# Both blocks of an octet's weighted products, run together after the third score of the next octet

## The chip, the cores and the metric

The kernel runs on one core of a Trainium2 chip. A core has a matrix engine (PE, TensorE), a vector engine (DVE), a scalar engine (ACT), a general one (POOL) and a queue engine for transfers (SP). They run side by side, each its own program in order, and wait for each other on semaphores. The time is device microseconds (us) of one execution.

## What is computed

Two layers on x (8 batches, 128 tokens, 256 channels): a gated long convolution, a quantised MLP, a cross attention with 16 heads of width 8, and a mixture of experts. The change touches only the attention:

```python
dot = jnp.einsum('bhdt,bhds->bhts', q, k) / math.sqrt(HEAD_DIM)
mask = target_mask[:, :, :, None] * source_mask[:, :, None, :]
dot = mask * dot - (1.0 - mask) * NEG
amap = jax.nn.softmax(dot, axis=-1) * mask
out = jnp.einsum('bhts,bhds->bhdt', amap, v)
```

## The kernel before

The attention runs over 16 octets (`NO`), each 8 heads of one batch; octets 2b and 2b+1 are batch b. For each octet o, PE does this:

- `max_pair(o, p)`, p = 0 to 3 (line 1292): the products of query and key once, four matmuls a pair, into banks 0 and 1 or 2 and 3. DVE's `maximum` (line 982, a reduction over 1024 columns) takes each row's maximum and frees the banks. These run two octets ahead: octet o of the program holds the pairs of octet o+2 (`ahead`).
- `add_max(o)` (lines 1314 and 1318): the maxima are added to the queries, in a bank that ACT copies to `Q2` (line 488).
- `score(o, i)`, i = 0 to 7 (line 1331): the scores of one head, two matmuls of 32 rows, into a whole bank. ACT's `exp_head` (line 482) takes the exponential of that bank into `PR`, 128x512 each.
- `weigh(o, a)`, a = 0 and 1 (line 1346): the weighted products of four heads, over 128 rows and 32 columns each; it needs the exponentials of scores 4a to 4a+3. Each call is 8 matmuls, which the trace shows as 16 instructions. The result gathers in bank 6, and DVE's `take_ov` (line 989) copies it out after the two octets of a batch.

Scores and `add_max` share three banks (4, 5 and 7) in turn, nine uses in each octet, in the order score 0 to 4, `add_max` of the next octet, score 5 to 7. `bank_free` makes each use wait until ACT has read the use three before it. So score 2 of an octet waits for the exponential of score 7 of the octet before it, score 5 for that of score 3.

After `take_ov`, SP carries each of the first six batches through DRAM and back, POOL adds it to X (lines 698 to 700), and DVE copies the transposed rows (line 1039), on which `logits(0)` (line 1413, in octet 15) and the experts wait. Octet 14 has PE's `turn_early` in place of pairs, and ACT's `take_parts` (line 496) stands ahead of the exponential of its score 3.

Of the kernel before, what the change touches and what calls it, by code (L numbers as in the profile page):

```python
# [21 lines left out]
NO = 2 * B  # L22
# [4 lines left out]
def flamingo_program(nc, x, ctx, ctxT, mask, maskT, kpad, skip, gains, kern, biasq, wqkvT, bqk, bv,  # L27
# [5 lines left out]
    with stack:  # L33
# [149 lines left out]
        def need(eng, name, n):  # L183

            if not (isinstance(n, int) and n <= 0):
                eng.wait_ge(S[name], n)
# [966 lines left out]
        def _(pe):  # L1153
# [85 lines left out]
            def stay_warm(bank, n):  # L1239

                for _ in range(n):
                    mm(PS[:, bank, :], identb[:, :], kq[:, :, :].rearrange("p k f -> p (k f)"), start=True, stop=True)  # L1242
# [39 lines left out]
            def max_pair(o, p):  # L1282

                j, b2, a0 = places(o)
                a = a0 + p // 2
                if o % 4 == 0 and p == 0:
                    pe.wait_ge(q_in[j], 48)
                need(pe, "s_used", 4 * o + p - 1)
                for half in range(2):
                    for g in (2 * (p % 2), 2 * (p % 2) + 1):  # L1290
                        rows = slice(32 * g, 32 * g + RQ)
                        last = mm(PS[:, g, half * L:(half + 1) * L], QS[j][rows, a, b2, half * 128:(half + 1) * 128],  # L1292
                                  KS[j][rows, a, b2, :], start=True, stop=True)
                last.then_inc(S["s_ps"], 1)

            def bank_free(use):

                octet, at = (use - 3 - 1) // 9, (use - 3 - 1) % 9
                if use < 3:
                    pe.wait_ge(S["q_done"], 4)  # L1300
                elif at == 5 and octet == NO - 1:
                    pe.wait_ge(S["p_done"], 8 * octet + 3)
                elif use == 3 or at == 5:
                    pe.wait_ge(S["q2_done"], octet + 2)
                else:
                    pe.wait_ge(S["p_done"], 8 * octet + at + (1 if at < 5 else 0))

            def add_max(o):

                j, b2, a0 = places(o)  # L1310
                bank = turn_bank(use_of_max(o))
                pe.wait_ge(S["nm_done"], 2 * o + 2)
                bank_free(use_of_max(o))
                mm(PS[:, bank, :], identr[:, :], QS[j][:, a0:a0 + 2, b2, :], start=True, stop=False, skip_group_check=True)
                for a in range(2):
                    for half in range(2):
                        c = a * L + half * 128
                        last = mm(PS[:, bank, c:c + 128], NM[:, o % 2, a, half, :], identr[:, :], start=False, stop=(a + half == 2), skip_group_check=True)
                last.then_inc(S["aux_ps"], 1)

            def score(o, i):

                j, b2, a0 = places(o)
                a, g = i // 4, i % 4
                if i == 0:
                    pe.wait_ge(S["q2_done"], o + 1)
                bank = turn_bank(use_of_score(o, i))
                bank_free(use_of_score(o, i))
                rows = slice(32 * g, 32 * g + RQ)
                for k in range(2):  # L1330
                    last = mm(PS[:, bank, k * L:(k + 1) * L], KS[j][rows, a0 + a, b2, k * 128:(k + 1) * 128],  # L1331
                              Q2[rows, o % 2, a, :], start=True, stop=True)
                last.then_inc(S["e_ps"], 1)

            def weigh(o, a):

                b, first = o // 2, o % 2 == 0
                if first and a == 0:
                    pe.wait_ge(S["vz_done"], 2 * b + 2)
                    pe.wait_ge(S["vz_zero"], 6)  # L1340
                    need(pe, "ov_done", b)
                pe.wait_ge(S["p_done"], 8 * o + 4 * a + 4)
                c = slice((o % 2) * L, (o % 2 + 1) * L)
                for k in range(2):
                    for g in range(4):
                        last = mm(PS[32 * g:32 * g + 32, 6, c], VZ[b % 2][:, k, g, 2 * (o % 2) + a, :], PR[o % 2][4 * a + g][:, k * L:(k + 1) * L],  # L1346
                                  start=(first and a == 0 and k == 0), stop=(not first and a == 1 and k == 1), skip_group_check=True)
                last.then_inc(S["pv_done"], 1)
# [19 lines left out]
            def octet(o, between=()):  # L1368

                def ahead(p):  # L1370
                    if o + 2 < NO:
                        max_pair(o + 2, p)
                    elif p < len(between):
                        between[p]()

                score(o, 0)
                score(o, 1)
                ahead(0)
                score(o, 2)
                if o > 0:  # L1380
                    weigh(o - 1, 1)
                else:
                    stay_warm(6, 4)
                score(o, 3)
                ahead(1)
                score(o, 4)
                if o + 1 < NO:
                    add_max(o + 1)
                score(o, 5)
                ahead(2)  # L1390
                score(o, 6)
                ahead(3)
                score(o, 7)
                weigh(o, 0)

            for o in range(NO - 2):
                octet(o)
# [11 lines left out]
            def logits(t):  # L1409
                pe.wait_ge(S["xt_done"], 2 * t + 1)  # L1410
                for b in range(4 * t, 4 * t + 4):
                    for k in range(2):
                        last = mm(PS[:, 2, (b % 4) * (NE + 1):(b % 4 + 1) * (NE + 1)], XT[:, k, b, :], rt[:, k, :], start=(k == 0), stop=(k == 1))
                last.then_inc(S["l_ps"], 1)
# [55 lines left out]
            def turn_early(k):  # L1470
                pe.wait_ge(S["s_used"], 4 * NO)
                turn_x([(k, b, place(4 * k + b)) for b in range(4)], k == 1)

            octet(NO - 2, (lambda: None, lambda: None, lambda: turn_early(0), lambda: turn_early(1)))
            pe.wait_ge(S["router_in"], 32)
            octet(NO - 1, (lambda: None, lambda: logits(0)))
            weigh(NO - 1, 1)
            pe.wait_ge(S["cbt_zero"], 3)
            pe.wait_ge(S["xtl_done"], 1)
# [123 lines left out]
```

## Time and profile before

| | us |
|---|---|
| median of 3 runs | 380.58 |
| lowest and highest run | 378.11, 380.94 |
| the profiled execution, its own time | 380.58 |
| its span in the trace | 378.7 |
| busy in the span: PE | 353.2 (93%) |
| DVE | 277.6 (73%) |
| ACT | 170.0 (45%) |
| POOL | 143.3 (38%) |

The time is the span and 1.9 us around it. A share of the span is an average over stages: the octets run from about 130 to 222 us of it, and only what bounds that stage says what a change there is worth. Times in the rows below are us from the start of the span.

### The profile page before, as it was taken

How to read it: one execution, taken by the hardware profiler on the slowest of the kernel's cores; microseconds unless marked ns; L12 is line 12 of the kernel's file. 1: busy time of each engine (PE TensorE's matmuls, PEld its weight loads, DVE VectorE, ACT ScalarE, POOL GpSimd, SP SyncE). 2: the span in 40 equal slices, each digit the busy share in tenths (PEclk: the TensorE clock that was granted, in tenths of full speed). 3: DMA queues.
4: the chain of work that ended last, by engine and by line, in shares of the span. 5: the costliest groups of instructions: out<-in, count | busy, mean ns of one | idle time of the engine just before them, and what ended most of it. 6: DMA issues, size and time to landing. Idle time of an engine off the chain costs nothing.

```text
span 378.7 us, 6555 instructions
## 1 busy us (share of the span) xinstructions
PE 353.2 (93%) x2390; PEld 243.9 (64%) x2390; DVE 277.6 (73%) x437; ACT 170.0 (45%) x310; POOL 143.3 (38%) x163
## 2 busy tenths in 40 slices
PE   6999999958679999999999999989999999999993
PEld 4644444724223566666666657968888888888863
DVE  3979899887956989999999898764445554545445
ACT  2600001765023289888888663534433432443320
POOL 1586696730316301235566378203301310330100
PEclk9699999987988999999999989999999999999998
DMA  7815322280024401121113401014331442252003
GB/s 271 284 32 162 81 64 97 95 323 2 29 86 175 172 2 33 41 60 51 45 51 100 124 1 43 2 46 121 103 118 64 138 144 75 81 157 75 20 0 111
DMA packets 24976, 34.82 MB, mean 92 GB/s; under 512 B 5210, under 2 KB 14946, under 8 KB 24820
## 3 DMA queue, kind: packets, MB, share of 16 engines
q1 hardware_dynamic: 23940, 33.92, 28.3%
q10 hardware_dynamic: 1008, 0.54, 0.5%
q8 instruction: 17, 0.28, 0.3%
q14 instruction: 11, 0.09, 0.1%
HBM read 25.26 MB, written 2.89 MB: 74 GB/s over the span
## 4 chain that ended last, share of the span: by engine, by line
PE 72%; DVE 17%; DMA 4%; issue 2%; ACT 2%; SPq 1%; POOL 1%; DVEq 0%; POOLq 0%; ACTq 0%
PE PS L1443 7%; PE PS L1444 7%; PE PS L1445 7%; PE PS L1346 5%; PE PS L1331 5%; PE PS L1191 4%; PE PS L1462 4%; PE PS L1461 4%; PE PS L1292 4%; PE PS L1460 4%; PE PS L1192 4%; PE PS L1195 4%; PE PS L1242 3%; DVE bst L772 2%; DVE negm L982 2%
## 5 line engine op out<-in xcount | busy, mean ns | idle before, releaser
L982 DVE TENSOR_REDUCE negm<-PS 128x4 f32<-128x1024 f32 x64 | 75.3, 1217 | 6.7 <-PE PS L1292 6.7
L707 POOL TENSOR_TENSOR KS<-C,QS 128x768 fp32r<-128x768 f32 x17 | 31.8, 1870 | 94.8 <-ACT QS L535 94.6
L552 ACT ACTIVATE QS<-osb 128x512 fp32r<-128x512 f32 x33 | 20.8, 632 | 72.8 <-DVE osb L1095 72.8
L1087 DVE TENSOR_TENSOR KVP<-KVP,PS 128x512 f32<-128x512 f32 x33 | 22.7, 687 | 38.9 <-PE PS L1445 36.5
L1443 PE MATMUL PS<-HI,QS 128*128 128x512 f32 x128 | 50.4, 394 | 0.3 <-DVE osb L1095 0.3
L1444 PE MATMUL PS<-LO,QS 128*128 128x512 f32 x128 | 50.2, 392 | 0.0
L1445 PE MATMUL PS<-HI,KS 128*128 128x512 f32 x128 | 49.8, 389 | 0.0
L1102 DVE TENSOR_TENSOR KS<-osb,QS 128x512 fp32r<-128x512 f32 x33 | 23.7, 718 | 22.4 <-ACT QS L552 22.3
L482 ACT ACTIVATE KVP<-PS 128x512 f32<-128x512 f32 x64 | 34.0, 600 | 8.4 <-PE PS L1331 7.6
L1460 PE MATMUL PS<-QS 128*128 128x256 f32 x128 | 36.4, 284 | 0.0
L1461 PE MATMUL PS<-KS,QS 128*128 128x256 f32 x128 | 36.2, 283 | 0.0
L1462 PE MATMUL PS<-QS,KS 128*128 128x256 f32 x128 | 36.2, 283 | 0.0
L1292 PE MATMUL PS<-KS,QS 32*128 32x256 f32 x256 | 34.8, 305 | 0.8 <-DVE negm L982 0.8
L1331 PE MATMUL PS<-Q,KS 32*128 32x256 f32 x256 | 34.4, 323 | 0.9 <-ACT KVP L482 0.7
L610 POOL TENSOR_TENSOR KVP<-VT,VA 128x1024 f32<-128x1024 f32 x15 | 31.8, 2126 | 7.8 <-PE PS L1195 7.8
L1242 PE MATMUL PS<-kq,identb 128*128 128x512 bf16 x118 | 31.7, 415 | 2.5 <-DVE X L926 2.3
L1331 PEld LDWEIGHTS PS<-Q,KS 32*128 32x128 f32 x256 | 22.7, 183 | 15.8 <-issue 6.9
L1292 PEld LDWEIGHTS PS<-KS,QS 32*128 32x128 f32 x256 | 25.2, 183 | 4.6 <-DVE negm L982 2.8
L1443 PEld LDWEIGHTS PS<-HI,QS 128*128 128x128 f32 x128 | 24.1, 189 | 5.5 <-issue 1.2
L1445 PEld LDWEIGHTS PS<-HI,KS 128*128 128x128 f32 x128 | 24.0, 188 | 5.3
L1444 PEld LDWEIGHTS PS<-LO,QS 128*128 128x128 f32 x128 | 24.1, 189 | 4.0
L1460 PEld LDWEIGHTS PS<-QS 128*128 128x128 f32 x128 | 24.4, 191 | 1.9 <-issue 0.8
(217 smaller groups left out, 686.1 us busy)
## 6 DMA issues: line engine op xcount, KB each, us to landing
C<-wpack_in SPq DMA_DIRECT2D x12, 384.0 KB, 3.7
KVP<-cb_dram SPq DMA_DIRECT2D x32, 128.0 KB, 3.0
KS<-KVP SPq DMA_DIRECT2D x12, 256.0 KB, 2.8
T<-kpad_in SPq DMA_DIRECT2D x16, 128.0 KB, 3.1
QS<-HI SPq DMA_DIRECT2D x8, 256.0 KB, 2.5
C<-wpack_in SPq DMA_DIRECT2D x4, 448.0 KB, 3.8
od_dram<-T SPq DMA_DIRECT2D x12, 128.0 KB
X<-x_in SPq DMA_DIRECT2D x2, 512.0 KB, 5.4
```

The lines of the kernel that those rows point to most:

```text
L482: act.activation(PR[o % 2][i], PS[:, turn_bank(use_of_score(o, i)), :], ACT.Exp).then_inc(S["p_done"], 1)
L610: pool.tensor_tensor(o, v, c, ALU.mult).then_inc(S["kv_done"], 1)
L982: dve.tensor_reduce(negm[:, o % 2, p // 2, g:g + 2, :], banks(g, 2).rearrange("p (g h s) -> p g h s", g=2, h=2), AX.X, ALU.max, negate=Tru ...
L1242: mm(PS[:, bank, :], identb[:, :], kq[:, :, :].rearrange("p k f -> p (k f)"), start=True, stop=True)
L1292: last = mm(PS[:, g, half * L:(half + 1) * L], QS[j][rows, a, b2, half * 128:(half + 1) * 128], KS[j][rows, a, b2, :], start=True, stop=True)
L1331: last = mm(PS[:, bank, k * L:(k + 1) * L], KS[j][rows, a0 + a, b2, k * 128:(k + 1) * 128], Q2[rows, o % 2, a, :], start=True, stop=True)
L1443: mm(o, WHI[r][:, c], xh[:, k, :, :], start=(k == 0), stop=False)
L1444: mm(o, WHI[r][:, c], xl[:, k, :, :], start=False, stop=False)
L1445: last = mm(o, WLO[r][:, c], xh[:, k, :, :], start=False, stop=(k == 1))
L1460: mm(o, HHI[m % 2][:, c], WHI[r][:, 512:768], start=False, stop=False, skip_group_check=True)
L1461: mm(o, HHI[m % 2][:, c], WLO[r][:, 512:768], start=False, stop=False, skip_group_check=True)
L1462: last = mm(o, HLO[m % 2][:, c], WHI[r][:, 512:768], start=False, stop=False, skip_group_check=True)
```

## The change

`weigh(o, 0)` stood at the end of octet o, after its score 7. It now stands in octet o+1 after score 2, right ahead of `weigh(o, 1)`, which stood there already. For the last octet both stand behind it, as before. No instruction is added or removed, and the programs of DVE, ACT, POOL and SP are the same row for row.

```diff
@@ -1378,6 +1378,7 @@
                 ahead(0)
                 score(o, 2)
                 if o > 0:
+                    weigh(o - 1, 0)
                     weigh(o - 1, 1)
                 else:
                     stay_warm(6, 4)
@@ -1391,7 +1392,6 @@
                 score(o, 6)
                 ahead(3)
                 score(o, 7)
-                weigh(o, 0)
 
             for o in range(NO - 2):
                 octet(o)
@@ -1474,6 +1474,7 @@
             octet(NO - 2, (lambda: None, lambda: None, lambda: turn_early(0), lambda: turn_early(1)))
             pe.wait_ge(S["router_in"], 32)
             octet(NO - 1, (lambda: None, lambda: logits(0)))
+            weigh(NO - 1, 0)
             weigh(NO - 1, 1)
```

The first place is PE's program from the end of octet 1 to the middle of octet 2. A row of line 1331 that waits and the one behind it are one score, the four of line 1292 are a pair, and the eight of line 1346 are one `weigh`; `p_done` counts ACT's exponentials. Before:

```order
L1346 MATMUL PS<-KVP,CT 32x256 [waits p_done]
L1346 MATMUL PS<-KVP,CT 32x256 x7
L1331 MATMUL PS<-Q,KS 128x256 [waits p_done,q2_done]
L1331 MATMUL PS<-Q,KS 128x256
L1331 MATMUL PS<-Q,KS 128x256 [waits p_done]
L1331 MATMUL PS<-Q,KS 128x256
L1292 MATMUL PS<-KS,QS 128x256 [waits s_used,q_in1]
L1292 MATMUL PS<-KS,QS 128x256 x3
L1331 MATMUL PS<-Q,KS 128x256 [waits p_done]
L1331 MATMUL PS<-Q,KS 128x256
L1346 MATMUL PS<-KVP,CT 32x256 [waits p_done]
L1346 MATMUL PS<-KVP,CT 32x256 x7
```

After the change, the same stretch of PE's program:

```order
L1331 MATMUL PS<-Q,KS 128x256 [waits p_done,q2_done]
L1331 MATMUL PS<-Q,KS 128x256
L1331 MATMUL PS<-Q,KS 128x256 [waits p_done]
L1331 MATMUL PS<-Q,KS 128x256
L1292 MATMUL PS<-KS,QS 128x256 [waits s_used,q_in1]
L1292 MATMUL PS<-KS,QS 128x256 x3
L1331 MATMUL PS<-Q,KS 128x256 [waits p_done]
L1331 MATMUL PS<-Q,KS 128x256
L1346 MATMUL PS<-KVP,CT 32x256 [waits p_done]
L1346 MATMUL PS<-KVP,CT 32x256 x7
L1346 MATMUL PS<-KVP,CT 32x256 [waits p_done]
L1346 MATMUL PS<-KVP,CT 32x256 x7
```

The first `weigh` moved behind scores 0 to 2 and the pair between them, and stands against the second one. The order of all else is kept.

The second place is PE's program from score 7 of octet 14 to the end of octet 15, where line 1413 is `logits(0)`. Before:

```order
L1331 MATMUL PS<-Q,KS 128x256 x2
L1346 MATMUL PS<-osb,OT 32x256 x8
L1331 MATMUL PS<-Q,KS 128x256 x6
L1346 MATMUL PS<-CG,OT 32x256 x3
L1346 MATMUL PS<-XN,OT 32x256
L1346 MATMUL PS<-CG,OT 32x256 x3
L1346 MATMUL PS<-XN,OT 32x256
L1331 MATMUL PS<-Q,KS 128x256 x2
L1413 MATMUL PS<-rt,VT 128x9 x8
L1331 MATMUL PS<-Q,KS 128x256 x8
L1346 MATMUL PS<-KVP,OT 32x256 x16
```

After the change:

```order
L1331 MATMUL PS<-Q,KS 128x256 x8
L1346 MATMUL PS<-osb,OT 32x256 x8
L1346 MATMUL PS<-CG,OT 32x256 x3
L1346 MATMUL PS<-XN,OT 32x256
L1346 MATMUL PS<-CG,OT 32x256 x3
L1346 MATMUL PS<-XN,OT 32x256
L1331 MATMUL PS<-Q,KS 128x256 x2
L1413 MATMUL PS<-rt,VT 128x9 x8
L1331 MATMUL PS<-Q,KS 128x256 x8
L1346 MATMUL PS<-KVP,OT 32x256 x16
```

The block of octet 14 moved in the same way; the 16 matmuls of the last octet, at the end, stay where they were.

## Rows read from the trace of the kernel before

**Rows 1.** The page: the chain that ended last, by engine.

```profile
PE 72%; DVE 17%; DMA 4%; issue 2%; ACT 2%; SPq 1%; POOL 1%; DVEq 0%; POOLq 0%; ACTq 0%
```

**Rows 2.** Busy time by stretch; columns stand in the first row.

```profile
core 0: us, PE busy (x) PEld busy (x) DVE busy (x) ACT busy (x) POOL busy (x), PEclk, DMA share, GB/s
156.60:167.40 10.80, 10.80 (x140) 7.27 (x140) 10.05 (x11) 9.33 (x19) 2.90 (x9) 1.00 0.18 53
167.40:178.30 10.90, 10.90 (x143) 7.38 (x144) 10.46 (x12) 9.44 (x19) 6.16 (x12) 1.00 0.18 53
214.10:222.70 8.60, 7.76 (x77) 4.55 (x74) 8.10 (x14) 4.45 (x10) 5.57 (x7) 0.80 0.21 63
```

**Rows 3.** Timeline of PE, octets 5 to 7: start, duration, instructions.

```profile
161.91 1.07 PE L1346 MATMUL PS<-KVP,CT 128*32 128x256 f32 x16
162.16 0.83 PE L1346 MATMUL PS<-KVP,CT 128*32 128x256 f32 x12
162.37 0.61 PE L1346 MATMUL PS<-KVP,CT 128*32 128x256 f32 x8
162.59 0.40 PE L1346 MATMUL PS<-KVP,CT 128*32 128x256 f32 x4
162.92 0.52 PE L1331 MATMUL PS<-Q,KS 32*128 32x256 f32 x6
...
172.79 1.07 PE L1346 MATMUL PS<-KVP,OT 128*32 128x256 f32 x16
```

**Rows 4.** Timeline of PE's weight loads: scores 0 and 3 of octet 6.

```profile
162.91 0.32 PEld L1331 LDWEIGHTS PS<-Q,KS 32*128 32x128 f32 x6 [0.41 <-issue]
164.58 0.18 PEld L1331 LDWEIGHTS PS<-Q,KS 32*128 32x128 f32 x1 [0.41 <-ACT osb L482]
```

**Rows 5.** Timeline of ACT, octet 6 from score 3, and what follows.

```profile
165.12 0.60 ACT L482 ACTIVATE osb<-PS 128x512 f32<-128x512 f32 x1
165.62 0.59 ACT L482 ACTIVATE CG<-PS 128x512 f32<-128x512 f32 x1
166.18 0.60 ACT L488 ACTIVATE Q<-PS 128x512 fp32r<-128x512 f32 x1
166.68 1.08 ACT L482 ACTIVATE CG<-PS 128x512 f32<-128x512 f32 x2
167.63 0.62 ACT L482 ACTIVATE XN<-PS 128x512 f32<-128x512 f32 x1
168.93 2.76 ACT L482 ACTIVATE KVP<-PS 128x512 f32<-128x512 f32 x5 [0.67 <-PE PS L1331]
```

**Rows 6.** Timeline of DVE, octet 6.

```profile
164.86 0.68 DVE L989 COPY T<-PS 128x512 f32<-128x512 f32 x1
165.46 1.22 DVE L982 TENSOR_REDUCE negm<-PS 128x4 f32<-128x1024 f32 x1
166.85 2.36 DVE L982 TENSOR_REDUCE negm<-PS 128x4 f32<-128x1024 f32 x2 [0.17 <-PE PS L1292]
```

**Rows 7.** Timeline of ACT, octets 0, 1 and 12.

```profile
135.09 0.62 ACT L482 ACTIVATE XN<-PS 128x512 f32<-128x512 f32 x1
...
137.98 0.60 ACT L482 ACTIVATE KVP<-PS 128x512 f32<-128x512 f32 x1
...
198.17 0.60 ACT L482 ACTIVATE osb<-PS 128x512 f32<-128x512 f32 x1
```

**Rows 8.** Timeline of ACT, octet 14.

```profile
208.82 0.85 ACT L496 ACTIVATE T<-PS,side 128x256 f32<-128x256 f32 x2
209.53 0.63 ACT L482 ACTIVATE osb<-PS 128x512 f32<-128x512 f32 x1
...
212.78 0.60 ACT L482 ACTIVATE XN<-PS 128x512 f32<-128x512 f32 x1 [0.42 <-PE PS L1331]
```

**Rows 9.** Timeline of PE, octets 14 and 15.

```profile
210.21 0.50 PE L1331 MATMUL PS<-Q,KS 32*128 32x256 f32 x2 [0.25 <-ACT osb L482]
...
212.24 0.50 PE L1331 MATMUL PS<-Q,KS 32*128 32x256 f32 x2
212.67 1.07 PE L1346 MATMUL PS<-osb,OT 128*32 128x256 f32 x16
...
215.77 1.95 PE L1413 MATMUL PS<-rt,VT 128*128 128x9 f32 x16 [0.16 <-DVE VT L1039]
...
219.37 3.45 PE L1346 MATMUL PS<-KVP,OT 128*32 128x256 f32 x32
```

**Rows 10.** Timeline of DVE, octets 12 to 15.

```profile
197.91 0.68 DVE L989 COPY T<-PS 128x512 f32<-128x512 f32 x1
...
214.51 1.21 DVE L1039 COPY VT<-PS 128x1024 f32<-128x1024 f32 x1
...
217.83 0.20 DVE L1046 COPY LG<-PS 128x36 f32<-128x36 f32 x1
```

## The prediction

> **What bounds the kernel now.** I began with the chain on the page: PE holds 72% of it [rows 1]. That is a mean, so I went to the stretches of two octets each. In the octets PE is busy for the whole of them, 10.80 of 10.80 us and 10.90 of 10.90; DVE has 10.05 and 10.46, ACT 9.33 and 9.44 [rows 2]. Three engines are within 15% of each other, and PE is the one that never pauses. Whoever shortens PE alone can win some 0.3 us an octet before DVE binds; whoever makes PE or ACT wait loses at once. One octet is 5.44 us: the block at 161.91 to that at 172.79 is two [rows 3].
>
> Next the timeline, for how the engines hand over. A `weigh` comes in four waves of four instructions, 0.215 us apart (162.16, 162.37, 162.59), and the first weight load of the score behind it is at 162.91, 1.00 us after the block's start at 161.91 [rows 3, 4]. ACT works through octet 6 from score 3 without a gap: exponentials at 165.12, 165.62, the copy of Q2 at 166.18, then 166.68, one more, and 167.63, which ends at 168.25 [rows 5]. Then it waits 0.67 us, since PE is in the `weigh` that this change moves, and score 0 comes only after it.
>
> **What the change does, part by part.**
>
> *Removed: the block between score 7 and score 0.* ACT gets scores 0 and 1 earlier, by up to 1 us. Alone that would be good.
>
> *Added: the block in the middle.* It stands behind score 2, and score 2 waits for a bank that only the exponential of the last octet's score 7 frees. The second half of the pair needs that exponential too. So the whole pair, both halves, starts after ACT has finished score 7, and score 3 starts after the pair. From score 3 to score 7 ACT has six things to do in a row. That is a loop, and its length is a floor under the octet:
>
> - start of the exponential of score 3 to the end of that of score 7: 168.25 - 165.12 = 3.13 us [rows 5];
> - ACT's end to the score that waited for it: 209.53 + 0.63 = 210.16 to 210.21, 0.05 us [rows 8, 9];
> - a score that starts on an idle or differently used array, up to the `weigh` behind it: 212.24 to 212.67, 0.43 us [rows 9];
> - the pair: one block and its exit is 1.00, and four more waves at 0.215 are 0.86, so 1.86 us [rows 3, 4];
> - first load of score 3 to its exponential: 164.58 to 165.12, 0.54 us [rows 4, 5].
>
> The sum is 6.01 us against 5.44. In the kernel before this loop doesn't close: the exponential of score 7 ended at 168.25, while PE was still in its block, and scores 0 to 2 went together when it ended.
>
> *Does something else bind first?* DVE: the pair 1 is issued with score 3, its reduction started 0.34 us after that exponential, and the next at 166.85, 1.73 us after; pair 0 of the next octet needs that one, so 1.73 + 1.22 + 0.05 = 3.00 us, ahead of score 2's 3.18 (3.13 + 0.05) [rows 5, 6]. The last reduction ends some 1.1 us later, and the next octet's pair 2 needs only pair 0's. `take_ov` waits for the pair's end and then runs 0.6 us, while score 3 and pair 1 are under way, as now. DVE has some 5.1 of 6.01 us. Its room for waits grows; I cost it at nothing. PE itself has under 5.1 us of work (below), POOL's and SP's orders don't change.
>
> *The joint of the two blocks* isn't in the trace at full clock. The best it can be is one more wave, 0.215; the worst is the exit of a block with all that belongs to it, a second 1.00 us for the second half, 0.14 us more for the pair. Both halves use the same rows, columns and bank, and inside a block the change from one to the next key half costs nothing beyond a wave, so I take 0.215.
>
> **The sum, along the chain.**
>
> - First pair: the exponential of score 7 of octet 0 ends at 135.09 + 0.62 = 135.71; that of score 3 of octet 1 starts at 135.71 + 0.05 + 0.43 + 1.86 + 0.54 = 138.59, against 137.98: 0.6 us late [rows 7].
> - Eleven octets on it stood at 198.17, 5.47 each [rows 7]; now at 138.59 + 11 x 6.01 = 204.70. Late by 6.5 us.
> - Octet 13: 210.71.
> - Octet 14: `take_parts` stands ahead of the exponential of score 3 and waits for the pair's last product. The pair ends 1.07 + 0.86 = 1.93 us after its start, the two copies take 209.53 - 208.82 = 0.71 and the handover 0.04: 2.68, where score 3 alone would need 1.86 + 0.54 = 2.40. So 0.28 more: 210.71 + 6.01 + 0.28 = 217.00, against 209.53, 7.5 us late [rows 3, 8, 9].
> - From there to the end of score 7's exponential is as now, 212.78 + 0.60 - 209.53 = 3.85: 220.85. Then 0.05 + 0.43 + 1.86 to score 3 of octet 15, and 0.43 to `logits(0)`, a change of array again: 223.62, against 215.77 [rows 8, 9]. Late by 7.85 us.
>
> `logits(0)` also needs DVE's copy at 214.51, which goes back over DMAs to the `take_ov` at 197.91 [rows 9, 10]. That `take_ov` moves by about 6.4 us, to 204.3, so the copy ends at 214.51 + 1.21 + 6.4 = 222.1, before 223.6: no second delay, but a floor of 6.4 us even if octets 13 to 15 ran free. Behind `logits(0)` DVE's routing begins with its result (217.83) and all the rest follows [rows 10]: nothing there changes length. The two last blocks ran at half the clock (32 instructions in 3.45 us, granted clock 0.80 of that stretch) [rows 2, 9]; I leave that as it is.
>
> The profiled execution took 380.58 us, which is also the median: 380.58 + 7.85 = **388.4 us**, 2.1% more.
>
> **A rule against a row.** Each way in or out of a block costs: a load after the last wave begins is at 162.91, not at 162.59 + 0.215, so 0.11 us beyond the wave [rows 3, 4]. In the Trainium skill, TensorEngine Tiling, under Key Properties, it says that changing the tiling mode drains the engine, while staying within one mode does not. The gap agrees. By that rule the change saves an exit and an entry in every octet; it is the ground of the first rival, and the loop above is what speaks against its whole gain.
>
> **The rivals.**
>
> *PE is what counts, and it gets shorter (faster).* The joint saves 2.00 - 1.86 = 0.14 us; score 7 runs on into score 0 without the exit (0.11) and the load after it, some 0.1 more: near 0.35 an octet, until DVE's 5.03 to 5.23 of two-octet stretches binds. At 0.3 over 15 octets the time is 376.1. For it: PE never pauses now [rows 2]. Against it: it needs the pair to start before ACT ends score 7. The point from which it decides is ACT's 3.13 us falling under 3.13 - 0.57 = 2.56, and ACT has six operations of about 0.5 us apart. Chance 0.04.
>
> *The loss is covered (within 1%).* If half of the pair ran ahead of the waiting score, the loop would be 5.15 us and PE or DVE would bind near 5.3 to 5.5 us, so 0.14 less to 0.06 more over 15 octets: 378.5 to 381.5. PE's matmuls do pass each other between row groups (the load of three scores goes out before the pair), but a wait in its program holds all behind it.  Chance 0.06.
>
> *It is worse (392 to 400).* PE now pauses about 1 us in each octet. Where it paused before, at 214 to 219, the clock fell to half for the next blocks, and a pair took 3.45 in place of 1.93 us [rows 2, 9]. Each time that happens in the octets it costs 1.5 us; five times are 396. Chance 0.10.
>
> **How the numbers follow.** The forecast has 0.80. Its lower end: a lone score costs 0.33 in place of 0.43, when its weights load early (14 x 0.1 = 1.4), and a run at the low end of those shown (380.58 - 378.11 = 2.5): 384.5. Its upper end: the worst joint (15 x 0.14 = 2.1) and one pair at half clock (1.5): 392. A measurement of this kernel can tell about 1% (3.8 us) from no change. Faster 0.04, same 0.06, slower 0.90.
>
> **What would show it.** Right: ACT's exponentials of score 3 stand 6.0 us apart; in ACT's waits the one for line 1331 grows to about 1.3 us per octet, all at score 3; PE waits about 0.8 to 1 us per octet for line 482, at scores 0 to 2; DVE waits about 0.8 us per octet; a pair takes 1.93 us; `logits(0)` starts near 223.6. Wrong in the loop: PE shows no waits and octets of 5.1 to 5.2 us. Wrong in the joint: a gap of more than 0.22 us between the fourth and the fifth wave. Wrong in DVE: its reductions still run without a gap. Wrong in the clock: granted clock under 1.00 between 135 and 215.

## The result, and the profile after

The changed kernel takes 399.5 us (median of 12 runs, 395.79 to 406.83) against 380.93 before (12 runs). The ratio is 1.045, 95% interval 1.040 to 1.049: slower, and 7.5 us beyond the upper end of the forecast range. The profiled execution took 402.88 us with a span of 401.0 us; four of the twelve runs were that long, and they are left out of the ratio.

The page of the changed kernel, the rows of busy time and of granted clock in 40 slices of the span:

```profile
PE 373.5 (93%) x2390; PEld 258.3 (64%) x2390; DVE 276.3 (69%) x437; ACT 168.9 (42%) x310; POOL 142.1 (35%) x163
PEclk9899999989989888898896597999999999999999
```

DVE, ACT and POOL did the same work in the same time; PE has 20 us more. The second row tells where: the clock dips from the 14th slice to the 25th, which are the octets and the end of the last one. The table of stretches, two octets each, with the columns of [rows 2]:

```profile
148.30:161.90 13.60, 13.51 (x143) 9.11 (x140) 10.03 (x10) 9.18 (x19) 1.35 (x6) 0.87 0.11 31
161.90:175.50 13.60, 13.53 (x143) 9.02 (x139) 10.22 (x11) 9.17 (x19) 4.47 (x11) 0.87 0.15 42
216.40:235.50 19.10, 18.36 (x145) 11.59 (x147) 11.87 (x21) 11.21 (x23) 10.35 (x17) 0.66 0.26 76
```

Two octets took 10.8 us before and take 13.6 now, at a granted clock of 0.87 in place of 1.00. PE's busy time fills the stretch in both. Only its count of instructions shows that it does less in a microsecond: 143 in 10.9 us then, 143 in 13.6 now.

The timeline of ACT in the changed kernel, from score 3 of octet 3 to score 3 of octet 5, which answers [rows 5]:

```profile
150.98 1.09 ACT L482 ACTIVATE KVP<-PS 128x512 f32<-128x512 f32 x2 [1.40 <-PE PS L1331]
...
158.60 0.60 ACT L482 ACTIVATE osb<-PS 128x512 f32<-128x512 f32 x1 [3.02 <-PE PS L1331]
159.09 0.59 ACT L482 ACTIVATE CG<-PS 128x512 f32<-128x512 f32 x1
159.66 0.60 ACT L488 ACTIVATE Q<-PS 128x512 fp32r<-128x512 f32 x1
160.15 1.08 ACT L482 ACTIVATE CG<-PS 128x512 f32<-128x512 f32 x2
161.11 0.62 ACT L482 ACTIVATE XN<-PS 128x512 f32<-128x512 f32 x1
161.58 1.61 ACT L482 ACTIVATE KVP<-PS 128x512 f32<-128x512 f32 x3
164.60 0.60 ACT L482 ACTIVATE KVP<-PS 128x512 f32<-128x512 f32 x1 [1.41 <-PE PS L1331]
```

The exponentials of score 3 stand at 150.98, 158.60 and 164.60: one octet of 7.62 us, one of 6.00. That pattern goes on to octet 12. The 6.00 is the loop of the forecast. In the long octet ACT waits 3.02 us for PE, in the short one 1.41. The timeline of PE tells why, here for the pairs of those two octets, as in [rows 3]:

```profile
154.16 0.47 PE L1331 MATMUL PS<-Q,KS 32*128 32x256 f32 x1
...
154.44 0.41 PE L1331 MATMUL PS<-Q,KS 32*128 32x256 f32 x1
154.78 3.35 PE L1346 MATMUL PS<-KVP,OT 128*32 128x256 f32 x32
158.06 0.38 PE L1331 MATMUL PS<-Q,KS 32*128 32x256 f32 x1
...
162.20 1.07 PE L1346 MATMUL PS<-osb,CT 128*32 128x256 f32 x16
...
162.66 0.61 PE L1346 MATMUL PS<-osb,CT 128*32 128x256 f32 x8
163.09 0.39 PE L1346 MATMUL PS<-CG,CT 128*32 128x256 f32 x3
...
164.07 0.38 PE L1331 MATMUL PS<-Q,KS 32*128 32x256 f32 x1
```

The first pair took from 154.78 to the score at 158.06, 3.28 us. The granted clock of the stretches around it, with the columns of [rows 2]:

```profile
150.90:154.30 3.40, 3.35 (x33) 2.74 (x30) 2.81 (x3) 3.32 (x7) 0.00 (x0) 1.00 0.19 43
154.30:157.70 3.40, 3.40 (x34) 1.64 (x34) 1.90 (x2) 1.28 (x3) 0.44 (x2) 0.50 0.02 5
157.70:161.90 4.20, 4.16 (x44) 3.19 (x37) 3.42 (x4) 3.30 (x7) 0.00 (x0) 1.00 0.11 30
```

The clock fell to 0.50, which is 1.2 GHz, at 154.3, half a microsecond before the pair began, and came back at 157.7, just before its end. Ahead of the fall PE had put out single scores and pairs of maxima. The second pair ran at full clock: from 162.20 to 164.07, 1.87 us, 1.86 in the forecast. Its joint is in the rows too: waves at 162.66 and 163.09 are two steps of 0.215 apart, with the joint in one of them.

From the exponential of score 3 in octet 0 (129.75) to that in octet 12 (213.11) are 83.4 us; 12 loops of 6.01 are 72.1. The rest, 11.2, is seven pairs at half clock, 1.6 each. From 215.7 to 229.4 the clock stays at 0.50, and octets 13 and 14 take 8.30 and 9.17 us: nine long octets of fourteen in this execution.

### The profile page after: what moved, and what is told of

It is laid out like the page before. It is cut to its first block, busy times and chain, and to the rows that moved or that the text cites. A ratio compares the mean times of both kernels' runs of the same rounds, so it can differ in the third digit from the quotient of the medians.

```text
span 401.0 us, 6555 instructions
## 1 busy us (share of the span) xinstructions
PE 373.5 (93%) x2390; PEld 258.3 (64%) x2390; DVE 276.3 (69%) x437; ACT 168.9 (42%) x310; POOL 142.1 (35%) x163
## 4 chain that ended last, share of the span: by engine, by line
PE 81%; DVE 11%; ACT 2%; POOL 2%; DMA 2%; issue 1%; DVEq 0%; SPq 0%; ACTq 0%
PE PS L1346 11%; PE PS L1331 10%; PE PS L1443 7%; PE PS L1444 7%; PE PS L1445 7%; PE PS L1292 4%; PE PS L1462 3%; PE PS L1461 3%; PE PS L1460 3%; PE PS L1191 3%; PE PS L1192 3%; PE PS L1195 3%; PE PS L1242 3%; DVE bst L772 2%; PE PS L1314 2%; PE PS L1318 2%
## 5 line engine op out<-in xcount | busy, mean ns | idle before, releaser
L1331 PE MATMUL PS<-Q,KS 32*128 32x256 f32 x256 | 49.3, 344 | 1.9 <-ACT KVP L482 0.7
L1331 PEld LDWEIGHTS PS<-Q,KS 32*128 32x128 f32 x256 | 32.6, 198 | 17.0 <-issue 11.9
L1292 PE MATMUL PS<-KS,QS 32*128 32x256 f32 x256 | 37.1, 327 | 0.6 <-DVE negm L982 0.6
L1242 PE MATMUL PS<-kq,identb 128*128 128x512 bf16 x118 | 30.5, 403 | 3.1 <-DVE X L926 2.8
L1292 PEld LDWEIGHTS PS<-KS,QS 32*128 32x128 f32 x256 | 26.3, 193 | 4.1 <-DVE negm L982 2.3
L482 ACT ACTIVATE osb<-PS 128x512 f32<-128x512 f32 x32 | 17.6, 622 | 20.1 <-PE PS L1331 20.1
```

Of the source, the lines that this page charges most:

```text
L482: act.activation(PR[o % 2][i], PS[:, turn_bank(use_of_score(o, i)), :], ACT.Exp).then_inc(S["p_done"], 1)
```

## The experiments

Two causes were to be told apart: the loop, which the forecast had, and the clock, which it had as a side case. My theory was that the clock falls because PE, between two pairs, only issues single scores as ACT frees their banks (I call that stretch thin).

**Keep PE at work where it waits.**

```diff
+            def fill(o, n):
+                need(pe, "ov_done", o // 2)
+                for _ in range(n):
+                    mm(PS[:, 6, :], ZB[:, :], kq[:, :, :].rearrange("p k f -> p (k f)"), start=False, stop=False, skip_group_check=True)
...
+                if o > 0:
+                    fill(o - 1, 3)
                 score(o, 0)
                 score(o, 1)
                 ahead(0)
```

> The changed kernel, with three full-array matmuls of a zero tile (512 columns each, about 0.22 us) added into bank 6 ahead of score 0 of every octet from 1 on. They add zeros, and stand where PE waits for ACT anyway: score 7 ends about 2.1 us after the exponential of score 3 has begun, score 2 can start at 3.18 us. Theory (a loop of 6.0 us through ACT, score 2 and the pair, plus a clock that falls because the stretch between two pairs is thin): the loop does not grow, the granted clock stays 1.00 from 135 to 215 us, every octet takes 6.0 us, and the time is 387 to 390, about 10 below the changed kernel. Rival (the clock falls because of the pair itself, whatever stands before it): octets of 7.6 us remain, 397 or more. Second rival (the fillers are not hidden): octets of 6.5 us or more, 395 or more at full clock.

Measured: 387.4 us (386.6 to 388.7), 1.016 of the kernel before (1.004 to 1.027). The stretches of this kernel, with the columns of [rows 2]:

```profile
148.30:161.90 13.60, 13.28 (x159) 9.41 (x162) 11.58 (x12) 10.99 (x22) 2.28 (x8) 1.00 0.13 33
161.90:175.50 13.60, 13.12 (x160) 8.89 (x159) 12.17 (x13) 10.69 (x21) 6.24 (x11) 1.00 0.19 54
```

Its ACT timeline, score 3 of two octets in turn:

```profile
160.06 1.08 ACT L483 ACTIVATE KVP<-PS 128x512 f32<-128x512 f32 x2 [0.96 <-PE PS L1333]
...
166.07 0.60 ACT L483 ACTIVATE osb<-PS 128x512 f32<-128x512 f32 x1 [0.96 <-PE PS L1333]
```

And its PE timeline, from a score 7 over the fillers (the trace shows two of three) and the burst of scores to the pair and the next score 3:

```profile
161.92 0.39 PE L1333 MATMUL PS<-Q,KS 32*128 32x256 f32 x2
162.47 0.59 PE L1373 MATMUL PS<-kq,ZB 128*128 128x512 bf16 x2 [0.16 <-issue]
163.00 0.62 PE L1333 MATMUL PS<-Q,KS 32*128 32x256 f32 x5
...
163.67 1.93 PE L1348 MATMUL PS<-KVP,CT 128*32 128x256 f32 x32
165.53 0.38 PE L1333 MATMUL PS<-Q,KS 32*128 32x256 f32 x1
```

More work for PE made the kernel 12 us faster. The clock stays at 1.00, the exponentials of score 3 are 6.01 us apart (160.06, 166.07) in each of the first thirteen octets, and the pair takes 1.86 us (163.67 to 165.53). This is the kernel that the forecast described: 388.4 said, 387.4 measured. It separates the two costs. The ratio gives the loop some 6 us (0.016 of 381; 1.5 to 10 by its interval). The traces are sharper: from score 3 of octet 0 to `logits(0)` are 91.02 us here against 83.19 before, 7.83 more. The clock's part is some 12 us by the medians (399.5 - 387.4).

**One filler in place of three.**

```diff
-                    fill(o - 1, 3)
+                    fill(o - 1, 1)
```

> As the kernel with three fillers ahead of score 0 (387.4), but with one. Theory (the clock falls when the stretch between two pairs is thin): octets are 6.0 us where the clock holds, and part of them 7.6; between 387 and 399, the granted clock says which. Rival (one full-array matmul is enough to keep the clock): 387 to 388, all octets 6.0 us.

Measured: 397.5 us (391.1 to 400.1). The first stretch of the octets still had its clock, the next four not, the last one again; the first two rows:

```profile
134.60:148.30 13.70, 13.20 (x167) 9.68 (x171) 11.74 (x12) 10.91 (x22) 1.26 (x6) 1.00 0.07 20
148.30:161.90 13.60, 13.10 (x146) 8.96 (x144) 10.01 (x11) 9.18 (x19) 1.32 (x7) 0.87 0.11 31
```

Octets of 6.0 and of 7.64 us, four of fourteen of the long kind in the profiled run, against nine in the changed kernel's and none with three fillers. So one filler helps here and isn't enough.

**The same fillers behind score 2, against the pair.**

```diff
+                    fill(o - 1, 3)
                     weigh(o - 1, 0)
                     weigh(o - 1, 1)
```

> The same three matmuls of a zero tile, but behind score 2 and right ahead of the pair, so inside the loop and not in the thin stretch. Theory: the loop grows by about 0.65 us, and the stretch from one pair to the fillers of the next is as thin as in the changed kernel, so the clock still falls in about every second octet; octets of 6.7 and of 8.5 to 9 us, time 405 to 420. Rival (only the amount of full-array work in each octet counts for the clock, wherever it stands): granted clock 1.00, octets of 6.7 us, 397 to 400.

Measured: 401.3 us (398.6 to 403.2). ACT's timeline, score 3 of two octets in turn:

```profile
185.06 1.09 ACT L483 ACTIVATE KVP<-PS 128x512 f32<-128x512 f32 x2 [2.16 <-PE PS L1333]
...
191.82 0.60 ACT L483 ACTIVATE osb<-PS 128x512 f32<-128x512 f32 x1 [2.16 <-PE PS L1333]
```

The loop grew by what stands in it, to 6.76 us (191.82 - 185.06). But the clock fell in three of the first four octets and then held for ten, though the stretch ahead was as thin as before:

```profile
148.30:161.90 13.60, 12.86 (x97) 7.74 (x99) 8.20 (x7) 7.69 (x16) 1.36 (x6) 0.67 0.10 30
175.50:189.10 13.60, 13.19 (x143) 9.00 (x144) 10.67 (x13) 9.28 (x20) 6.27 (x11) 1.00 0.15 43
```

Here my theory of the clock missed (it gave 405 us or more), and the rival was nearer (397 to 400, with the clock at 1.00 throughout): the fillers lowered the number of falls in this place too. So the wait ahead of the pair isn't the whole of the cause; what else decides is left open.

**Take the first block out from behind the wait.**

```diff
                 ahead(0)
-                score(o, 2)
                 if o > 0:
                     weigh(o - 1, 0)
+                score(o, 2)
+                if o > 0:
                     weigh(o - 1, 1)
```

> The changed kernel with one line moved: the first block of the pair stands ahead of score 2, the second behind it. Theory (loop): the first block no longer waits for the exponential of score 7, so the loop is 0.86 us shorter, 5.15 us, and PE or DVE bind at 5.3 to 5.5; the clock stays at 1.00; time 378 to 382. Rival (what costs is that the block left the end of the octet and ACT gets its scores in another rhythm): octets of 5.8 to 6.0 us, 386 or more.

Measured: 432.8 us (428.6 to 448.1), ratio 1.125 (1.107 to 1.143). A clear miss. Its PE timeline at full clock, from pair 0 over the first block and score 2 to the second block and score 3:

```profile
147.51 0.50 PE L1292 MATMUL PS<-KS,QS 32*128 32x256 f32 x4
147.94 1.07 PE L1346 MATMUL PS<-osb,OT 128*32 128x256 f32 x16
148.94 0.49 PE L1331 MATMUL PS<-Q,KS 32*128 32x256 f32 x2
149.37 0.42 PE L1346 MATMUL PS<-CG,OT 128*32 128x256 f32 x3
...
150.37 0.38 PE L1331 MATMUL PS<-Q,KS 32*128 32x256 f32 x1
```

I had taken away the first block's wait for score 7, but not its place in the order: it stands behind pair 0, which waits for DVE 3.00 us after the exponential of score 3. So its full 1.00 us comes after that wait, then score 2, then the other block: 3.00 + 0.43 + 1.00 + 0.43 + 1.00 + 0.54 = 6.40, and at full clock the octets are 6.39 to 6.49. At 166.7 the clock fell and did not come back for 96 us; octets at half clock took 10.3. The stretch behind the fall, again with the columns of [rows 2]:

```profile
173.00:194.00 21.00, 20.96 (x140) 13.31 (x140) 10.74 (x12) 10.14 (x20) 6.18 (x11) 0.50 0.10 27
```

**The pair in every second octet.**

```diff
                 score(o, 2)
                 if o > 0:
-                    weigh(o - 1, 0)
+                    if o % 2 == 1:
+                        weigh(o - 1, 0)
                     weigh(o - 1, 1)
...
                 score(o, 7)
+                if o % 2 == 1:
+                    weigh(o, 0)
...
-            weigh(NO - 1, 0)
             weigh(NO - 1, 1)
```

> The pair stands together only in the odd octets (8 pairs); the even octets have their blocks apart as in the kernel before. Theory (loop): each odd octet costs 0.57 us more than before, 8 x 0.57 = 4.6, so 385 at full clock; each fall of the clock on a pair adds 1.6, so 385 to 392. Rival (the cost comes only once pairs follow each other): within 1 us of the kernel before.

Measured: 393.0 us (391.9 to 396.3), ratio 1.033 (1.018 to 1.048), 1 us over the upper end of what the theory gave. In octets 1 to 13 the three pairs at full clock took 6.00 and 6.01 us, the four with a fall 7.4 to 7.7, and the octets without a pair 5.4 to 5.6. The price belongs to each pair by itself, and falls come even where only every second octet has its pair.

**The pair behind score 3.**

```diff
                 score(o, 2)
-                if o > 0:
-                    weigh(o - 1, 0)
-                    weigh(o - 1, 1)
-                else:
+                if o == 0:
                     stay_warm(6, 4)
                 score(o, 3)
+                if o > 0:
+                    weigh(o - 1, 0)
+                    weigh(o - 1, 1)
```

> The changed kernel with the pair behind score 3 instead of score 2. Theory (a pair lets only three uses of the banks run ahead, wherever it stands; between two pairs ACT has six in a row): the loop is from the exponential of score 4 over that of the next score 0 and score 3. With the copy of Q2 0.85 us behind score 4, since PE has to do the maxima first, it is 3.37 + 0.05 + 0.43 + 1.86 + 0.54 = 6.25 us; at half clock 1.6 more. Time 391 at full clock, 391 to 405. Rival (only the wait of score 2 for score 7's exponential costs): octets of 5.4 to 5.6 us, 380 to 383.

Measured: 411.0 us (409.6 to 413.2), ratio 1.082 (1.070 to 1.094), 6 us over the upper end of what was said. At full clock it is 6.27 us from the exponential of score 4 to the next one (147.49 to 153.76), where the sum gave 6.25, and 6.34 or 6.35 from score 3 to score 3. The other octets took 7.6 to 9.6: the clock stayed at 0.50 for up to 14 us at a time, which the range left out. So it isn't the wait of score 2 that costs. In either place the pair puts 1.86 us on PE while ACT has three banks of work at most.

**Shorten ACT, in both orders.**

```diff
-                act.activation(PR[o % 2][i], PS[:, turn_bank(use_of_score(o, i)), :], ACT.Exp).then_inc(S["p_done"], 1)
+                act.activation(PR[o % 2][i][:, 0:L], PS[:, turn_bank(use_of_score(o, i)), 0:L], ACT.Exp).then_inc(S["p_done"], 1)
...
-                    last = mm(PS[32 * g:32 * g + 32, 6, c], VZ[b % 2][:, k, g, 2 * (o % 2) + a, :], PR[o % 2][4 * a + g][:, k * L:(k + 1) * L],
+                    last = mm(PS[32 * g:32 * g + 32, 6, c], VZ[b % 2][:, k, g, 2 * (o % 2) + a, :], PR[o % 2][4 * a + g][:, 0:L],
```

> The changed kernel with ACT's exponential over 256 of the 512 columns of a bank, and the weighted products reading those columns for both key halves, so part of the attention is left out; PE has the same matmuls. Theory (loop through ACT): two ACT operations over 128x256 took 0.85 us in the trace of before, so an exponential takes about 0.4 instead of 0.6 and ACT's part of the loop falls from 3.13 to about 2.65 us (the copy of Q2 still waits for PE): octets of about 5.5 us, 380 to 383 at full clock, up to 390 with falls. Rival (the pair itself, or PE, sets the 6.0 us): octets stay at 6.0 and 7.6 us, 387 or more.

> The kernel before with the same shortened exponentials (part of the attention is left out). Theory: PE binds there and not ACT, so octets stay within 0.1 us of 5.4 and the time within 2 us of the kernel before. Rival (ACT already bound in the kernel before): octets of 5.2 us or less, 377 or less.

Measured: 380.2 us for the order before, ratio 0.999 (0.995 to 1.004): ACT's 0.2 us less per exponential are worth nothing there. With the pair together, 395.3 us (393.2 to 397.9), 5 us over what was said, and octets at full clock of 5.84 to 5.94, shorter than 6.01 but not 5.5. ACT's timeline and then PE's say who holds it:

```profile
175.22 0.66 ACT L482 ACTIVATE KVP<-PS 128x256 f32<-128x256 f32 x2 [3.31 <-PE PS L1331]
...
178.23 0.38 PE L1292 MATMUL PS<-KS,QS 32*128 32x256 f32 x2 [0.24 <-DVE negm L982]
...
178.67 1.93 PE L1346 MATMUL PS<-KVP,OT 128*32 128x256 f32 x32
180.53 0.38 PE L1331 MATMUL PS<-Q,KS 32*128 32x256 f32 x1
```

The exponential of score 3 had begun at 175.22. Pair 0 waited for DVE until 178.23, 3.01 us later: the 3.00 that the prediction put beside ACT's 3.18 and that my expectation for this run forgot. There are two loops through the pair, 6.01 us over ACT and 5.83 over DVE.

**Shorten DVE, with and without ACT.**

```diff
-                dve.tensor_reduce(negm[:, o % 2, p // 2, g:g + 2, :], banks(g, 2).rearrange("p (g h s) -> p g h s", g=2, h=2),
+                dve.tensor_reduce(negm[:, o % 2, p // 2, g:g + 2, :], banks(g, 2).rearrange("p (g h s) -> p g h s", g=2, h=2)[:, :, :, 0:128],
```

> The kernel with the pair together and the exponentials over half the columns (octets of 5.85 us at full clock, where the trace showed pair 0 waiting for DVE), and DVE's maxima also over half the keys (part of the attention is left out). Theory (two loops through score 2, 6.01 us over ACT and 3.00 + 0.43 + 1.86 + 0.54 = 5.83 us over DVE's reduction of pair 1 and pair 2): both are shorter now, and octets at full clock are 5.5 us or less; with falls of the clock 380 to 392. Rival (PE itself takes 5.85 us with the pair together): octets stay at 5.85.

> The changed kernel with DVE's maxima over half the keys alone (part of the attention is left out). Theory (the loop over ACT is the longer one): octets at full clock stay at 6.0 us, and the time at that of the changed kernel, 395 to 403. Rival (DVE's reductions set the 6.0 us): octets of 5.6 us or less.

Measured: with DVE alone shortened 403.7 us (397.1 to 411.0), ratio 1.049 (1.035 to 1.064), no different from the changed kernel's 1.045, and octets at full clock of 6.00 us. With both, 387.1 us (386.6 to 390.1), and score 3 stands 5.51 us apart in ACT's timeline:

```profile
154.74 0.38 ACT L482 ACTIVATE osb<-PS 128x256 f32<-128x256 f32 x1 [1.91 <-PE PS L1331]
...
160.25 0.66 ACT L482 ACTIVATE KVP<-PS 128x256 f32<-128x256 f32 x2 [1.91 <-PE PS L1331]
```

ACT alone made 6.01 to 5.85, DVE alone nothing, both 5.51. PE's own work is no more than 5.5 us with the pair together. The five octets with a fall still took 7.13 to 7.18.

## Why the prediction was wrong, point by point

- *The loop of 6.01 us* held: 6.00 in the changed kernel's octets at full clock, 6.01 in thirteen octets running with the fillers. Its parts held too, the pair with 1.87 us and the joint at one wave, not at an exit.
- *DVE does not bind first* held, by the 0.18 us that were named: with ACT shortened, it did.
- *The end*: with the fillers, octet 14 took 6.33 us (6.29 said), and `logits(0)` began at 221.04. That trace is 2.56 us ahead of the one before at score 3 of octet 0 (130.02 against 132.58), so 223.62 less that is 221.06. What did not hold is that nothing behind it changes length. From `logits(0)` to the end of the span are 162.9 us before (378.7 - 215.77), 163.8 in the changed kernel (401.0 - 237.16) and 165.9 with the fillers (386.9 - 221.04). Part of it is the clock behind `logits(0)`, at 0.50 for 3.4 us before and for about 6.9 in both others; the rest is open. So the meeting of 388.4 and 387.4 owes something to luck, the 7.83 us for 7.85 does not.
- **The step that failed is the clock.** The sum took every pair at 2.4 GHz, and the text left falls to a case of its own, "Each time that happens in the octets it costs 1.5 us; five times are 396", with a chance of 0.10. The price was near (1.6 up to octet 12). The case was the one that came, with the sign that the prediction named for it, a granted clock under 1.00 between 135 and 215, in almost every second octet and twice in a row near the end: 1.6 x 7 = 11.2 us up to octet 12, some 5 more in octets 13 and 14 (8.30 and 9.17 us against 6.01 and 6.29). I had seen the sign: the clock fell in the kernel before at 219, behind a stretch in which PE only put out scores as ACT freed banks [rows 2, 9]. I took it for a matter of the end, and did not ask which stretch of the new order looks like it. Every octet does, though only nine of fourteen fell.
- The upper end of the range allowed for one pair at half clock. Half of the 14 octets at half clock would have been 388.4 + 7 x 1.6 = 399.6 by an estimate after the fact; the rival stopped at five, 396.
- *PE waits for ACT*, as a thing to look for, was wrong: the changed kernel's PE has almost no idle time (13.51 of 13.60 us), since a lone score's matmul is shown with 0.3 to 0.5 us and reaches to the next one (154.16 and 154.44 above). The wait is seen at ACT, 1.4 us an octet (1.3 said), and at DVE, ahead of pair 1's reduction. DVE's timeline, octet 3:

```profile
151.22 1.22 DVE L982 TENSOR_REDUCE negm<-PS 128x4 f32<-128x1024 f32 x1 [1.02 <-PE PS L1292]
152.71 3.49 DVE L982 TENSOR_REDUCE negm<-PS 128x4 f32<-128x1024 f32 x3 [0.27 <-PE PS L1292]
```

- *The drain between array modes*: the joint saves its 0.14 us, as the first rival had it. The Trainium skill, TensorEngine Tiling (Key Properties), asks for a drain only where the mode changes; at the joint it doesn't, and the wave there comes after 0.215 us like any other. That PE's work falls below 5.44 us with it isn't shown: the shortest octet with the pair together was 5.50. It would not help, by an estimate from the rows: three uses in flight give ACT about 1.5 us of work, and a pair is 1.86 us with 0.97 (0.43 + 0.54) around it.

## What to carry to other kernels

Count how many results the consumer can hold in hand while the producer does something else. Two blocks of work that each fitted under that stock, at the two places of the kernel before, did not set its pace; put together they are longer than the stock, and the consumer's idle time closes a loop that can be summed beforehand from the trace. And ask of each new order how dense the work between its blocks is: where PE has to wait in small pieces, the clock can fall, and that cost some 12 us here where the loop cost 6 to 8. Matmuls that add zeros, put where PE waits, took the clock's part back. Which octets fall could not be told from the order alone.

## What the runs showed that I had not expected

- The busy share of PE did not tell what the clock would do: 10.80 of 10.80 us at granted 1.00 before, 20.96 of 21.00 at 0.50 in the kernel with the blocks apart.
- A fall can last. In that kernel the clock stayed at 0.50 for 96 us, 9 octets, with PE hardly idle by the profile; in the changed kernel it came back before each pair had ended, but for 14 us near the end. What holds it down isn't shown.
- The changed kernel's runs spread over 11 us (395.8 to 406.8), those with three fillers over 2.1 us. The spread goes with the time at the lower clock: the mean granted clock was 0.948 in the run of 395.8, 0.940 in that of 400.6 and 0.920 in that of 406.8.
